# Routed experts with stationary up weights, the inner dimension split 112 + 64, and no additions for empty slots

## The edit

The up product makes its weights stationary and moves the slots, so that its output has inner channels on the partitions and needs no transposition. One bank per matrix takes the first 128 channels of 256 slots (of which 112 are used); the last 64 channels go to the same bank's next columns, with slots 0 to 127 on partitions 0 to 63 and slots 128 to 255 on partitions 64 to 127 (column tiles). The down product contracts 112 rows, then 64 rows at partitions 0 or 64 (row tiles). `turn_g` and its copy are gone; w2 is loaded in four pieces, the last 64 rows twice. TensorE's loop over the middle experts is unrolled. The spare rows of y are gone: an empty slot's index lies beyond the bound and its row is skipped; four initial stores of 256 KB go with them.

```diff
+IC = 64
+IA = INTER - IC
...
-                    sp.dma_start(W2E[k], d["w2"][bass.ds(e * IH, IH), :].rearrange("p (i n) -> p i n", i=2))\
-                        .then_inc(S[f"e_w2{k}"], 16)
+                    sp.dma_start(W2E[k][0:IH, 0, :], d["w2"][bass.ds(e * IH, IH), 0:D]).then_inc(S[f"e_w2{k}"], 16)
+                    sp.dma_start(W2E[k][IH:IA, 0, :], d["w2"][bass.ds(e * IH, IA - IH), D:]).then_inc(S[f"e_w2{k}"], 16)
+                    for s in range(2):
+                        sp.dma_start(W2E[k][s * IC:(s + 1) * IC, 1, :], d["w2"][bass.ds(e * IH + (IA - IH), IC), D:])\
+                            .then_inc(S[f"e_w2{k}"], 16)
...
+                def up_last(e, k, fresh):
+                    pe.wait_ge(S["e_xbt"], NE * n + e + 1)
...
+                        pe.wait_ge(S["e_g"], 2 * (NE * n + e) - 2)
+                    for x in range(2):
+                        for c in range(C):
+                            for t in range(2):
+                                mm(PS[t * IC:(t + 1) * IC, 2 + 2 * (k % 2) + x, CAP:CAP + P],
+                                   weights(e, c, x * INTER + IA, IC), XBT[k % 2][:, c, t * P:(t + 1) * P],
+                                   start=(c == 0), stop=(c == C - 1), skip_group_check=True)
+                def up(e, k):
+                    for x in range(2):
+                        for c in range(C):
+                            last = mm(PS[:, 2 + 2 * (k % 2) + x, 0:CAP], weights(e, c, x * INTER, P), XBT[k % 2][:, c, :],
+                                      start=(c == 0), stop=(c == C - 1), skip_group_check=True)
+                        last.then_inc(S["e_h"], 1)
-                def turn_g(e, k, fresh):
...
                     for s in range(2):
-                        for i in range(2):
-                            last = mm(PS[:, 7, s * D:(s + 1) * D], GT[k % 2][:, i, s * P:(s + 1) * P], W2E[k][:, i, :],
-                                      start=(i == 0), stop=(i == 1))
+                        mm(PS[:, 6 + s, 0:D], GEA[k % 2][0:IA, s * P:(s + 1) * P], W2E[k][0:IA, 0, :], start=True, stop=False)
+                    for s in range(2):
+                        rows = slice(s * IC, (s + 1) * IC)
+                        last = mm(PS[:, 6 + s, 0:D], GEC[k % 2][rows, :], W2E[k][rows, 1, :], start=False, stop=True)
                     last.then_inc(S["e_out"], 1)
                 def step(e, k, h, first=False, last=False):
-                    up(e, k, 0, first and k < 2)
-                    if not (first and k == 0):
-                        turn_g(e - 1, before, first and k == 1)
-                    up(e, k, 1, first and k < 2)
+                    up(e, k)
                     if not (last and k == NB - 1):
                         turn_x(e + 1, after, h + (k + 1) // NB, first and k == 0)
                     if not (first and k == 0):
                         down(e - 1, before, h if k else h - 1, first and k == 1)
+                    if not (last and k == NB - 1):
+                        up_last(e + 1, after, first and k == 0)
...
-                with pe.Fori(1, NE // NB - 1) as h:
+                for h in range(1, NE // NB - 1):
...
-                                             OB[k][:, s, :], None, bounds_check=B * N + 2 * P - 1, oob_is_err=True,
+                                             OB[k][:, s, :], None, bounds_check=B * N - 1, oob_is_err=False,
                                              compute_op=ALU.add).then_inc(S[f"y_added{k % 2}"], 16)
```

More of the change, by code:

```diff
@@ L70, in macaron_kernel @@
         xbuf = nc.dram_tensor("xbuf", [SLOTS, ROW], F32, kind="Internal").ap()
-        y_dram = [[nc.dram_tensor(f"y{n}{k}", [B * N + 2 * P, D], F32, kind="Internal").ap() for k in "ab"] for n in range(2)]
+        y_dram = [[nc.dram_tensor(f"y{n}{k}", [B * N, D], F32, kind="Internal").ap() for k in "ab"] for n in range(2)]
         X = sb("X", [P, T, D])
@@ L190, in macaron_kernel @@
         XB = [take(stack_mem, 2 * ROW).rearrange("p (s r) -> p s r", s=2) for _ in range(NB)]
-        W2E = [take(stack_mem, 512)[0:IH, :].rearrange("p (i n) -> p i n", i=2) for _ in range(NB)]
+        W2E = [take(stack_mem, 512).rearrange("p (i n) -> p i n", i=2) for _ in range(NB)]
         XBT = [take(stack_mem, 512).rearrange("p (c s) -> p c s", c=C) for _ in range(2)]
@@ L197, in macaron_kernel @@
         GTS = take(e_mem, 3 * P).rearrange("p (k t) -> p k t", k=3)
-        GT = [take(e_mem, 512)[0:IH, :].rearrange("p (i s) -> p i s", i=2) for _ in range(2)]
         at[0] = 0
-        HE = [[take(e_mem, INTER) for _ in range(2)] for _ in range(2)]
-        GE = [[take(e_mem, INTER) for _ in range(2)] for _ in range(2)]
+        HEA = [take(e_mem, CAP) for _ in range(2)]
+        HEC = [take(e_mem, P) for _ in range(2)]
+        GEA = [take(e_mem, CAP) for _ in range(2)]
+        GEC = [take(e_mem, P) for _ in range(2)]
         at[0] = 0
@@ L255, in macaron_kernel @@
         e_xb0 e_xb1 e_xb2 e_xb3 e_w20 e_w21 e_w22 e_w23 e_meta e_xbt_psum e_xbt
-        e_h e_silu e_g e_gt_psum e_gt e_out e_ob pool_turn y_added0 y_added1 y_sum""".split()
+        e_h e_silu e_g e_out e_ob pool_turn y_added0 y_added1 y_sum""".split()
         S = {n: sem(n) for n in names}
@@ L293, in _ @@
             for n in range(2):
[L294 to L297, removed]
+                sp.dma_start(y_dram[n][1].rearrange("(t p) d -> p t d", p=P), bc(empty[:, 0, 0:D], [P, T, D], 1))\
                     .then_inc(S["init_rows"], 16)
@@ L763, in turn_x @@
                     last.then_inc(S["e_xbt_psum"], 1)
-                def up(e, k, s, fresh):
-                    if s == 0:
-                        pe.wait_ge(S["e_xbt"], NE * n + e + 1)
-                    if not fresh:
[L771 to L776, removed]
@@ L778, in turn_g @@
-                def turn_g(e, k, fresh):
-                    pe.wait_ge(S["e_g"], 2 * (NE * n + e) + 2)
-                    if not fresh:
-                        pe.wait_ge(S["e_gt"], NE * n + e)
-                    for i in range(2):
[L784 to L787, removed]
@@ L789, in down, with weights @@
-                def down(e, k, h, fresh):
-                    pe.wait_ge(S["e_gt"], NE * n + e + 1)
-                    pe.wait_ge(S[f"e_w2{k}"], 16 * (NE // NB) * n + 16 * (h + 1))
+                def weights(e, c, lo, width):
+                    at_e = e * (C * SI) + c * SI + lo
+                    return W13[:, at_e:at_e + width]
+                def up_last(e, k, fresh):
+                    pe.wait_ge(S["e_xbt"], NE * n + e + 1)
+                    if e == NE - NB:
+                        pe.wait_ge(S["w13_tail"], 16 * (n + 1))
+                    if not fresh:
+                        pe.wait_ge(S["e_g"], 2 * (NE * n + e) - 2)
[5 more added lines that the diff above has]
+                                   start=(c == 0), stop=(c == C - 1), skip_group_check=True)
@@ new lines, in up, with down @@
+                def up(e, k):
[4 more added lines that the diff above has]
+                        last.then_inc(S["e_h"], 1)
+                def down(e, k, h, fresh):
+                    pe.wait_ge(S["e_g"], 2 * (NE * n + e) + 2)
+                    pe.wait_ge(S[f"e_w2{k}"], 64 * (NE // NB) * n + 64 * (h + 1))
@@ L815, in experts @@
                 turn_x(0, 0, 0, True)
+                up_last(0, 0, True)
                 for k in range(NB):
                     step(k, k, 0, first=True)
-                with pe.Fori(1, NE // NB - 1) as h:
+                for h in range(1, NE // NB - 1):
                     for k in range(NB):
                         step(NB * h + k, k, h)
-                pe.wait_ge(S["w13_tail"], 16 * (n + 1))
                 for k in range(NB):
                     step(NE - NB + k, k, NE // NB - 1, last=True)
-                turn_g(NE - 1, NB - 1, False)
                 down(NE - 1, NB - 1, NE // NB - 1, False)
@@ L1321, in step @@
                     v.tensor_copy(meta_i[:, k, :], XB[k][:, :, D]).then_inc(S["e_meta"], 1)
[L1322 to L1328, removed]
                     if not (last and k == NB - 1):
                         turned(e + 1, k + 1, first and k == 0)
+                    if not (first and k < 2):
+                        dve.wait_ge(S["e_out"], NE * n + e - 1)
+                    for x, (dst, src, cols) in enumerate(((GEA, HEA, slice(0, CAP)), (GEC, HEC, slice(CAP, CAP + P)))):
+                        dve.wait_ge(S["e_silu"], 2 * (NE * n + e) + x + 1)
+                        dve.wait_ge(S["e_h"], 2 * (NE * n + e) + 2)
+                        v.tensor_tensor(dst[k % 2], src[k % 2], PS[:, 3 + 2 * (k % 2), cols], ALU.mult).then_inc(S["e_g"], 1)
                 turned(0, 0, True)
@@ L1669, in experts @@
             def experts(n):
[L1670 to L1675, removed]
                 def weigh(e, k, h, fresh):
@@ L1684, in weigh @@
                     for s in range(2):
-                        last = act_fn(OB[k][:, s, :], PS[:, 7, s * D:(s + 1) * D], ACT.Copy, scale=meta_w[:, k, s:s + 1])
```

(11 more changed lines are left out.)

## The program it belongs to

```python
CAPACITY, INTER, N_EXPERTS, TOP_K = 256, 176, 32, 6
top_w, top_i = _gate(xf, gate_w)
...
xb = xbuf[:E * CAP].reshape(E, CAP, D)          # tokens gathered into slots; unused slots stay 0
h = jax.nn.silu(jnp.einsum('ecd,edi->eci', xb, w1)) * jnp.einsum('ecd,edi->eci', xb, w3)
ob = jnp.einsum('eci,eid->ecd', h, w2).reshape(E * CAP, D)
y_pairs = ob[buf_idx] * w_s[:, None]
y = jnp.zeros((T, D), xf.dtype).at[t_s].add(y_pairs)
```

## Where the time went without the edit

| | us |
|---|---|
| median of 3 executions | 973.69 (973.14 to 974.5) |
| profiled execution: its time | 971.44 |
| profiled execution: its span | 969.6 |
| TensorE (PE) busy, of the span | 798.9 (82%) |
| VectorE (DVE) busy | 505.2 (52%) |
| ScalarE (ACT) busy | 454.5 (47%) |
| GpSimd (POOL) busy | 405.9 (42%) |

### Its profile

The page is one execution under the profiler, slowest core; times in us unless marked ns, Lnnn a source line. Parts: engine busy times, 40 slices in busy tenths (PEclk is TensorE's granted clock), DMA queues, the critical chain, the costliest instruction groups (busy, mean ns, idle before and its releaser), DMA issues.

```text
span 969.6 us, 14009 instructions
## 1 busy us (share of the span) xinstructions
PE 798.9 (82%) x4064; PEld 471.2 (49%) x4064; DVE 505.2 (52%) x1308; ACT 454.5 (47%) x915; POOL 405.9 (42%) x494
## 2 busy tenths in 40 slices
PE   6854678767699999964699999988975879999991
PEld 4531225545467777752243333232233547777770
DVE  5896797552123333314488898878744123333321
ACT  3256785331134444453457777757743114444440
POOL 0263100067536666660411222212275606666663
PEclk9985999788899999986799999999997989999995
DMA  8936778123567777759844333210122357777766
GB/s 263 314 112 168 207 188 364 70 96 135 164 162 152 144 144 149 151 80 125 153 104 100 76 83 69 60 24 22 32 103 87 138 167 141 147 147 152 150 112 161
DMA packets 108202, 131.30 MB, mean 135 GB/s; under 512 B 19256, under 2 KB 97016, under 8 KB 107256
## 3 DMA queue, kind: packets, MB, share of 16 engines
q1 hardware_dynamic: 85112, 99.69, 37.7%
q0 software_dynamic: 23040, 31.00, 19.5%
HBM read 74.23 MB, written 56.21 MB: 135 GB/s over the span
## 4 chain that ended last, share of the span: by engine, by line
PE 49%; issue 12%; DMA 11%; DVE 10%; POOL 8%; ACT 6%; SPq 3%; POOLq 1%; ACTq 0%; DVEq 0%
PE PS L773 9%; PE PS L798 6%; PE PS L870 6%; PE PS L886 6%; PE PS L944 6%; POOL xbuf L1881 4%; DMA y1b<-stack_mem,meta_i 4%; DMA y0b<-stack_mem,meta_i 3%; PE PS L761 2%; PE PS L456 2%; PE PS L545 2%; SPq L317 2%; DMA parts<-W 2%; PE PS L720 2%; PE PS L785 2%
## 5 line engine op out<-in xcount | busy, mean ns | idle before, releaser
L1359 DVE TENSOR_REDUCE nm<-PS 128x1 f32<-128x512 f32 x256 | 161.9, 682 | 36.4 <-PE PS L870 35.8
L773 PE MATMUL PS<-W,stack_mem 128*128 (+1 forms) x512 | 176.7, 469 | 3.4 <-DVE stack_mem L1310 3.4
L1795 ACT ACTIVATE e_mem<-PS 128x512 f32<-128x512 f32 x256 | 139.1, 600 | 56.1 <-PE PS L944 55.5
L1327 DVE TENSOR_TENSOR e_mem<-e_mem,PS 128x176 f32<-128x176 f32 x128 | 43.2, 337 | 218.8 <-ACT e_mem L1695 189.2
L1881 POOL DMA_INDIRECT xbuf<-W,idx x96 | 94.9, 989 | 89.9 <-issue 82.1
L798 PE MATMUL PS<-stack_mem,e_mem 88*128 88x256 f32 x512 | 121.3, 379 | 2.1 <-ACT e_mem L1675 2.1
L773 PEld LDWEIGHTS PS<-W,stack_mem 128*128 128x128 f32 x512 | 94.0, 194 | 37.0 <-DVE stack_mem L1310 4.7
L870 PE MATMUL PS<-stack_mem 96*128 96x512 bf16 x256 | 99.3, 395 | 13.3 <-DMA stack_mem<-parts 6.1
L1685 ACT ACTIVATE stack_mem<-PS,meta_w 128x256 f32<-128x256 f32 x128 | 53.7, 470 | 117.5 <-PE PS L798 117.5
L944 PE MATMUL PS<-stack_mem 99*128 99x512 bf16 x256 | 97.1, 385 | 3.0 <-ACT e_mem L1795 2.4
L798 PEld LDWEIGHTS PS<-stack_mem,e_mem 88*128 88x128 f32 x512 | 92.2, 190 | 13.1 <-ACT e_mem L1675 2.6
(11 more groups left out here) (208 smaller groups left out, 1277.2 us busy)
## 6 DMA issues: line engine op xcount, KB each, us to landing
stack_mem<-xbuf SPq DMA_DIRECT2D x64, 289.0 KB, 3.7
stack_mem<-w_dram SPq DMA_DIRECT2D x64, 176.0 KB
xbuf<-empty SPq DMA_DIRECT2D x2, 4624.0 KB, 26.6
parts<-W SPq DMA_DIRECT2D x64, 128.0 KB
W<-w_dram SPq DMA_DIRECT2D x2, 3136.0 KB, 24.2
stack_mem<-parts SPq DMA_DIRECT2D x32, 192.0 KB
stack_mem<-parts SPq DMA_DIRECT2D x64, 96.0 KB
W<-w_dram SPq DMA_DIRECT2D x1, 3584.0 KB, 12.5
```

The source lines that it names most:

```text
L773: last = mm(PS[:, 2 + 2 * (k % 2) + s, 0:2 * INTER], XBT[k % 2][:, c, s * P:(s + 1) * P], W13[:, bass.ds(e * (C * 2 * INTER) + c * 2 * INT ...
L1327: v.tensor_tensor(GE[k % 2][s], HE[k % 2][s], PS[:, 2 + 2 * (k % 2) + s, INTER:2 * INTER], ALU.mult)\
L1359: v.tensor_reduce(nm[:, w % 2, x // MU, x % MU:x % MU + 1], PS[:, row_bank(z), :], AX_X, ALU.max, negate=True).then_inc(S["u1_maxed"], 1)
L1795: act_fn(E[j % 2][:, m, :], PS[:, y % 3, :], ACT.Exp, scale=SCALE1).then_inc(S["u1_exp"], 1)
```

## A guess before measuring

TensorE was taken to bound both expert stages, its period falling from 4.98 to 4.34 us, taken as 4.4 us for GpSimd's floor; 0.58 us times 64 saves 37 us, from 973.7 to 937 us, range 924 to 966 us.

## On the chip

New time over old: 0.9922, so faster.

The changed kernel takes 964.67 us, the median of 8 executions (963.16 to 968.96), against 973.41 us for the kernel before (8 executions). The ratio is 0.9922 with a 95% interval of 0.9901 to 0.9944: faster by 0.8%, some 7.6 us (5.5 to 9.6), where 37 us were forecast. (The means of the eight executions, 965.7 and 973.3 us, lie 7.6 us apart, as the ratio has it; the medians lie 8.7 us apart.) The profiled execution took 968.92 us with a span of 967.0 us; it is one of the longer ones, so what the change is worth is read from the expert stages and not from the two spans. From the first transposes of a stage to the start of its last down product, the two stages last 163.8 and 163.0 us in the trace before and 160.4 and 159.8 us in the trace after, 6.6 us less together.

What follows compares the result with a forecast made beforehand.

Steps and rivals of the forecast that it cites:

- the sum of the period: TensorE's time per expert in both expert stages: streaming times adding to 4.34 us with both overlaps, against 4.98 us before.
- the main doubt: Whether tiles overlap in up and down: 4.34 us per expert with both overlaps, 4.77 with column tiles only, 5.64 with neither.
- the strongest way to a slower kernel: f32 tiles do not overlap: 64 times 0.66 us more, about 1016 us; slower by over 0.2% had chance 0.17.
- the attention matmuls from which the overlap was argued: Attention stage: eight matmuls of 512 columns, 32 weight columns each, end within 1.06 us; taken as bf16, not row tiles.
- the next limit: GpSimd's turn in the expert stages: 4.10 us plus an estimated 0.1 to 0.4 us gap, a floor of 4.2 to 4.5 us.
- Skipping the additions of empty slots: GpSimd's additions per expert: skipped empty slots may lower its floor and shorten the additions' landing; no size given.
- The four smaller loads of w2: Weight load per expert: four pieces instead of one add transfers; no size given.

## Looking back

### Why the prediction was wrong

The direction was right, and the size was wrong by a factor of about five: 37 us were forecast and some 7.6 us measured (ratio 0.9922, 0.9901 to 0.9944). The forecast took TensorE's time per expert, the period, to fall from 4.98 to 4.34 us and then 4.4 us for GpSimd's sake; it fell to 4.88 us. The measured 964.67 us lies just inside the stated range of 924 to 966 us, but that is luck: nothing in the prediction leads to that end of the range by the cause that acted. The direction too held by a narrow margin: 0.64 us of streaming per expert was saved, and 0.54 us that nobody had counted was lost again.

The main cause: TensorE pays for every change of the array's shape, and the prediction priced these changes at nothing. The changed kernel goes from the whole array to row tiles, from there to column tiles, and back to the whole array in each of 64 experts. The groups that follow take 0.63, 1.02 and 1.92 us. A kernel that has whole-array matmuls of as many moving columns in place of the tiles (it leaves out half of the sums of the last 64 channels) has no change of shape, and there the groups take 0.45, 0.89 and 1.73 us. That kernel had a period of 4.37 us instead of 4.88 us and took 935.8 us, a ratio to the kernel before of 0.9588 instead of 0.9922; the difference of 3.3% is 32.5 us, give or take some 3 us by the two intervals, and 64 times 0.51 us is 32.6 us. That a change costs the same however much tiled work follows was shown by issuing the tiled matmuls twice: only 0.88 and 0.43 us were added, their plain streaming. That it is the change that costs was shown by the same work with five changes per expert instead of three: 988.02 us, 23 us more, 0.36 us per expert.

The mechanism as the traces show it: with equal shapes the weights of the next group are loaded 0.27 to 0.37 us before the group's own place in the chain, under the matmuls before; across a change of shape they begin only about 0.07 us ahead, and the loader idles 0.17 to 0.33 us for nothing that the profile names. The Trainium skill says in "TensorEngine Tiling (Array Packing)", section "Key Properties", that changing the tiling mode, not just the tile, drains TensorE; the traces agree, and price it at 0.13 to 0.19 us each against the groups without a change.

The step that failed, then, was the sum of the period. It added streaming times only: up 1.73 us, column tiles 0.87 us, transposes 0.44 us, down 0.87 us and row tiles 0.43 us, together 4.34 us. Every one of these terms was right as a streaming time, within 0.02 us. The sum put three changes of shape at nothing, without a reason; they cost 0.20, 0.15 and 0.19 us more than the streaming, and 4.34 us became 4.88 us.

That f32 tiles overlap was the main doubt, and the strongest way to a slower kernel, because the attention matmuls from which the overlap was argued were taken to be bf16. They are f32: the view says so in its row, and its eight records are four matmuls of 512 columns, with two records each, as up and down have. So the kernel before already showed f32 column tiles side by side, and an excess with them. Its chain of waits in the attention stage:

```profile
558.37 0.99 PE PS L886 x8
559.37 0.32 PE PS L944
559.69 0.22 PE PS L870
559.91 0.22 PE PS L944
```

At 1.69 ns per column, four matmuls (L886) would take 3.46 us one after another and 0.87 us side by side; they took 0.99 us, and the first matmul behind them (L944, 99 rows, bf16) took 0.32 us where the next one of its kind took 0.22 us. That these 0.12 and 0.10 us are changes of shape was not tried in that stage, but they are of the size found here, and the sum could have asked for them.

The other points:
- In the experts f32 tiles overlap fully, both column and row tiles, which settles the doubt: the repeated work cost half of what it takes in sequence.
- GpSimd was taken as the next limit, at 4.2 to 4.5 us per expert, which is why 4.4 us were forecast. It did not act: with a TensorE period of 4.37 us it still waited for ScalarE, though before some turns only 0.08 us. At the end of a stage, where it waits for no one, it needs 3.81 us from one expert's second addition to the next one's, in the changed kernel and also in the kernel before (430.33 to 434.14 us of its trace), so the limit was set too high, and the trace before could have told.
- Skipping the additions of empty slots was thought to lower GpSimd's time. An addition stayed at 1.55 us; only bytes fell, from 31.00 to 26.83 MB in the software queue. Alone it is worth about 1.2 us (0 to 2.2).
- The four smaller loads of w2 and the unrolled instructions did no visible harm: with them in place the period came down to 4.37 us when the changes of shape were taken out.

The measured gain is so accounted for, within its interval: 64 times 0.10 us of TensorE's period is some 6 us (the two stages are 6.6 us shorter in the traces), and about 1.2 us come from the skipped additions and their initial stores, together 7 to 8 us against 7.6 us measured (5.5 to 9.6). Whether the 1.2 us are the stores at the start or the ends of the stages was not tried. With the additions put back into the changed kernel it took 967.91 us (ratio 0.9956, 0.9937 to 0.9976), which would make them worth 3 us, but that interval is too wide to tell 1 us from 3, and the two stages were no longer than in the changed kernel.

### What to carry to other kernels

Count the changes of array shape per loop, not only the moving columns: here each cost 0.13 to 0.19 us, the price of some 80 to 110 f32 columns at 1.69 ns, so a tiled group must save more than it costs to enter and to leave, and tiled work should be gathered into few long groups. A PE that is busy 20.00 of 20.00 us can still lose a tenth: look for idle time of the weight loader before a group, with nothing named as the cause. Such a gap says where to look and not what it costs (gaps of 0.33 us stood before losses of 0.13 and 0.18 us, and some gaps cost nothing), so compare the group's time with its columns. A floor of an engine is best read where it runs without waiting, at the end of a stage.

### What the runs showed of the hardware that was not expected

- Entering row tiles cost 0.18 us, going from row to column tiles 0.13 us, and back to the whole array 0.19 us, each against the same columns without a change; matmuls with 112 of 128 rows and 128 columns count as the whole array (0.87 us for 512 columns, no gap of the loader).
- Two f32 tiles, side by side in columns or in rows, doubled the throughput: once a group had begun, 1,024 more moving columns took 0.88 us in pairs and 512 more took 0.43 us, where 1,024 on the whole array take 1.73 us.
- An indirect addition of 128 slots' rows kept GpSimd busy for 1.55 us whether empty slots were skipped (the queue's bytes fell by 4.17 MB, a quarter of what 64 times 256 rows of 1 KB make) or not.
